# Products behind the attentions' reciprocals on GpSimd, and unused matmuls moved into the pause ahead of the second transposes

**Profiler page.** The page is one execution under the profiler, slowest core; times in us unless marked ns, Lnnn a source line. Parts: engine busy times, 40 slices in busy tenths (PEclk is TensorE's granted clock), DMA queues, the critical chain, the costliest instruction groups (busy, mean ns, idle before and its releaser), DMA issues.

```text
span 802.4 us, 12452 instructions
## 1 busy us (share of the span) xinstructions
PE 730.3 (91%) x4227; PEld 304.7 (38%) x4227; DVE 621.5 (77%) x1638; ACT 409.1 (51%) x819; POOL 82.7 (10%) x230
## 2 busy tenths in 40 slices
PE   5887999999999898989958999999999999987995
PEld 4433222232232234454334444333434344434542
DVE  7764978998989546679986789988779875506798
ACT  4622277788788823211032056457777777771200
POOL 1004022021201100000000404400000000000000
PEclk9896599999999987969988879999999999999898
DMA  4122112310000000000005240543100000000001
GB/s 136 29 57 67 51 48 74 88 35 15 12 12 15 15 7 1 0 13 0 1 0 147 70 104 14 122 120 79 28 8 8 8 9 8 9 20 9 1 0 53
DMA packets 17345, 29.95 MB, mean 37 GB/s; under 512 B 5097, under 2 KB 13561, under 8 KB 16121
## 3 DMA queue, kind: packets, MB, share of 16 engines
q1 hardware_dynamic: 17186, 29.03, 14.3%
q10 hardware_dynamic: 96, 0.13, 0.1%
HBM read 18.25 MB, written 6.16 MB: 30 GB/s over the span
## 4 chain that ended last, share of the span: by engine, by line
PE 62%; DVE 26%; issue 4%; ACT 3%; DMA 3%; SPq 1%; ACTq 0%; DVEq 0%; POOL 0%
PE PS L968 16%; PE PS L951 15%; PE PS L915 14%; DVE X L1316 7%; DVE MX L1422 4%; ACT PR L1070 2%; PE PS L599 2%; PE PS L852 2%; DVE st L1149 1%; PE PS L954 1%; PE PS L765 1%; DVE XN L1159 1%; PE PS L918 1%; DMA XD<-OG 1%; PE PS L612 1%
## 5 line engine op out<-in xcount | busy, mean ns | idle before, releaser
L1422 DVE TENSOR_REDUCE MX<-PS 128x1 f32<-128x512 f32 (+3 forms) x560 | 341.4, 668 | 74.0 <-PE PS L915 36.9
L1070 ACT ACTIVATE PR<-PS 128x512 f32<-128x512 f32 (+3 forms) x640 | 302.8, 539 | 116.7 <-PE PS L954 69.9
L915 PE MATMUL PS<-KSB,QSA 72*128 72x512 bf16 (+3 forms) x640 | 220.2, 368 | 7.3 <-DVE MX L1422 4.5
L951 PE MATMUL PS<-QSA,KSB 75*128 75x512 bf16 (+3 forms) x640 | 217.8, 358 | 6.0 <-ACT PR L1070 5.1
L968 PE MATMUL PS<-PR,V 128*16 128x512 f32 (+3 forms) x1280 | 152.0, 543 | 2.1 <-ACT PR L1070 1.7
L951 PEld LDWEIGHTS PS<-QSA,KSB 75*128 75x128 bf16 x640 | 61.8, 99 | 176.0 <-ACT PR L1070 126.4
L915 PEld LDWEIGHTS PS<-KSB,QSA 72*128 72x128 bf16 x640 | 64.0, 101 | 66.8 <-DVE MX L1422 30.3
L999 ACT ACTIVATE XD<-PS 128x512 f32<-128x512 f32 x24 | 17.6, 764 | 112.9 <-PE PS L612 112.7
L1316 DVE SCALAR_TENSOR_TENSOR X<-PS,SEL,X 128x128 f32<-128x128 f32 x256 | 71.3, 344 | 3.2 <-PE PS L765 1.4
L765 PE MATMUL PS<-We,XD 128*128 128x512 f32 x128 | 66.3, 652 | 3.9 <-DVE X L1316 3.8
L599 PE MATMUL PS<-onesb,identb 128*128 128x512 bf16 x224 | 56.1, 400 | 5.1 <-DVE XD L1468 3.8
(11 more groups left out here) (184 smaller groups left out, 615.7 us busy)
## 6 DMA issues: line engine op xcount, KB each, us to landing
QSA<-scr_q SPq DMA_DIRECT2D x18, 384.0 KB
KSB<-scr_k SPq DMA_DIRECT2D x12, 384.0 KB
XD<-OG SPq DMA_DIRECT2D x124, 32.0 KB
scr_q<-XD SPq DMA_DIRECT2D x24, 128.0 KB, 2.4
QSA<-scr_q SPq DMA_DIRECT2D x12, 192.0 KB
KSB<-scr_k SPq DMA_DIRECT2D x6, 192.0 KB
scr_k<-XN SPq DMA_DIRECT2D x9, 128.0 KB, 2.4
X<-in_L_attn_queries SPq DMA_DIRECT2D x2, 512.0 KB, 4.1
```

The lines of the kernel that those rows point to most:

```text
L915: mm = pe.matmul(dst[:, o:o + w], QS[0:SHIFT_ROW, 2 * b + c, 4 * g + i, s0:s0 + P], KSof(b, t0)[0:SHIFT_ROW, 4 * g + i, tl:tl + w], start= ...
L951: mm = pe.matmul(score_bank(n)[:, 0:CH - off], KSof(b, tt * P)[0:ROWS, 4 * g + i, tl:tl + P], QS[0:ROWS, 2 * b + c, 4 * g + i, off:CH], st ...
L1070: act.activation(PR[:, n % NSLOT, off:CH], score_bank(n)[:, 0:CH - off], ACT.Exp)\
L1422: dve.tensor_reduce(MX[:, u % 2, t0 // CH, st, i0:i0 + nh], bank(m % 4)[:, 0:nh * w].rearrange("p (i t) -> p i t", i=nh), AX, ALU.max)\
```

**Old kernel.**

| | before |
|---|---|
| time, median of 3 | 806.38 us |
| profiled execution / span | 804.16 us / 802.4 us |
| busy: TensorE, VectorE, ScalarE, GpSimd | 730.3, 621.5, 409.1, 82.7 us |
| granted clock, end of first attention, 290 to 295, 295 to 300, 300 to 305, 305 to 310 us | 1.00, 0.88, 0.50, 0.50 |
| granted clock, second transposes of k = 3, 345 to 350, 350 to 355, 355 to 360 us | 0.66, 0.50, 0.50 |
| granted clock, end of second attention, 730 to 735, 735 to 740, 740 to 745, 745 to 750, 750 to 755 us | 1.00, 0.66, 1.00, 0.66, 0.77 |
| second transposes and gates of k = 2 / k = 3 / k = 5 | 302.73 to 308.24 / 349.19 to 354.70 / 748.18 to 752.06 us |

**Task.**

```
x = queries                                    # (2, 1024, 128)
x = x + 0.5 * L0_ffn(layernorm(x))             # k = 0, routed per expert, top half of the tokens
x = x + L0_attn(layernorm(x), keys, values)    # k = 1, 16 heads of 8, 512 keys
x = x + 0.5 * L0_ffn(layernorm(x))             # k = 2
x = x + 0.5 * L1_ffn(layernorm(x))             # k = 3, top 2 of 8 experts per token
x = x + L1_attn(layernorm(x))                  # k = 4, causal, q and k normalised, W_out
x = x + 0.5 * L1_ffn(layernorm(x))             # k = 5

L0_attn: attn = softmax(q k^T / sqrt(8)); return attn v + queries
L1_attn: attn = softmax(masked q k^T / sqrt(8)); return (attn v) W_out
L0_ffn, L1_ffn: gates = softmax(x Wg + b), a selection by them, the experts' products
```

**Modification.** There are two parts. First, the products (and in the last chunk of the first attention the additions to X) that VectorE did behind its reciprocals are issued by GpSimd, piece by piece, each behind a semaphore that the reciprocal raises; VectorE then takes the moments of the last four tiles as GpSimd finishes them. Second, TensorE's 34 unused matmuls ahead of the first transposes of k = 2 become 22, 14 new ones stand between `first(0)` and the second transposes of k = 2, and the 4 ahead of the second transposes of k = 3 become 14 (k = 5 keeps 4).

```diff
@@ GpSimd, PLAN[0]
+                elif step[0] == "F" and step[1:3] == (B - 1, S // CH - 1):
+                    piece = FP * (NCH - 1) + step[3]
+                    cols = slice(piece * P, (piece + 1) * P)
+                    pool.wait_ge(sm("rden0"), piece + 1)
+                    link(pool.tensor_tensor(NUM[:, cols], NUM[:, cols], DEN[:, cols], ALU.mult))
+                    pool.tensor_tensor(Xf[:, cols], Xf[:, cols], NUM[:, cols], ALU.add).then_inc(sm("x_last0"), 1)
@@ GpSimd, PLAN[1]
+                elif step[0] == "F":
+                    piece0 = (2 * step[1] + step[2]) * CH + step[3] * P
+                    cols = slice(piece0, piece0 + P)
+                    finished += 1
+                    pool.wait_ge(sm("rden1"), finished)
+                    pool.tensor_tensor(NUM[:, cols], NUM[:, cols], DEN[:, cols], ALU.mult).then_inc(sm("ctx"), 1)
@@ TensorE, ffn0
                 if k != 0:
-                    keep_clock(34)
+                    keep_clock(22)
                 transpose_x(k, 0)
 ...
                 if k != 0:
                     first(0)
+                    keep_clock(14, 0)
                 transpose_x(k, 1)
@@ TensorE, ffn1
-                keep_clock(4, 6)
+                keep_clock(14 if k == 3 else 4, 6)
                 transpose_x(k, 1)
@@ VectorE, attention
-                        if a == 0 and c < NCH - 1:
-
-                            dve.reciprocal(DEN[:, cols], DEN[:, cols]).then_inc(sm("rden0"), 1)
-                            continue
-                        link(dve.reciprocal(DEN[:, cols], DEN[:, cols]))
-                        if a == 1:
-                            dve.tensor_tensor(NUM[:, cols], NUM[:, cols], DEN[:, cols], ALU.mult).then_inc(sm("ctx"), 1)
-                            continue
-                        link(dve.tensor_tensor(NUM[:, cols], NUM[:, cols], DEN[:, cols], ALU.mult))
-                        tile = X[:, c * CH // P + i, :]
-                        link(dve.tensor_tensor(tile, tile, NUM[:, cols], ALU.add))
-                        if i == FP - 1:
-                            moments(NCH - 1)
+                        dve.reciprocal(DEN[:, cols], DEN[:, cols]).then_inc(sm(f"rden{a}"), 1)
+                        if a == 0 and c == NCH - 1 and i == FP - 1:
+                            for piece in range(FP):
+                                dve.wait_ge(sm("x_last0"), piece + 1)
+                                n = c * CH // P + piece
+                                mark(dve.bn_stats(st6[:, n, :], X[:, n, :]))
                             normalise_tiles(2, J, NT)
```

More of the change, by code:

```diff
@@ L583, in _ @@
                 split_piece(1, i)
-            n = 0
+            finished = 0
             for step in PLAN[1]:
```

**Estimate beforehand.** Outside the attention bodies, a chain alternating between VectorE and TensorE was taken to set the end. Gains of 3.3 + 1.0 + 0.1 = 4.4 us off 806.4 gave 802.0 us, range 796.5 to 806.5.

**After the run.** Faster: a run takes 0.62% less time than it did.

The changed kernel took 800.26 us (median of 9, 798.96 to 801.03) against 803.92 us of the kernel before in 9 runs (802.39 to 811.38): a ratio of 0.9938, 95% interval 0.9919 to 0.9958, which is 5.0 us less. The two medians lie only 3.7 us apart; gains in this document go by the ratios, since the kernel before spreads widely (its median was 804.75 us in 34 further runs and 805.0 us in 23 others). The span of the profiled execution went from 802.4 to 797.2 us.

What follows compares the result with a forecast made beforehand.

Steps and rivals of the forecast that it cites:

- the term for the first attention's end: End of first attention: 2.1 us from GpSimd's product and addition plus 1.2 us net from full clock behind, 3.3 us gained.
- First step: End of first attention: GpSimd's product and addition, 0.45 us per 128 columns, nearly keep the reciprocals' pace; 2.1 us gained.
- Second step: Second transposes of k = 2 and k = 3: moved unused matmuls bring full clock; net 1.2 us and 1.0 us gained.
- Third step: Second attention, earlier chunks: moving products to GpSimd frees VectorE under a busy TensorE; at most 0.3 us back.
- Fourth step: End of second attention: GpSimd's first piece comes about 0.15 us later and nine unused matmuls bind; 0.1 to 0.2 us lost.
- The strongest way to the other side: Added matmuls stay at half clock, delaying both transposes about 2 us each, cancelling GpSimd's gain: 808.5 us; no separate chance given.

**Why the prediction was right in its number and wrong in two of its terms.**

The forecast was 4.4 us less (802.0 us, by a base of 806.4); measured are 5.0 us less, 800.26 us, with an interval of 3.4 to 6.5 us. The direction, the total and the term for the first attention's end held. That the total came out so near is partly luck: 2.2 us were booked for moved matmuls that brought nothing to be seen in the time, while the second attention, booked at 0.1 us, brought about 1.4 us by the traces, and some of the measured gain is found in no stretch.

**The main cause is GpSimd's work, above all at the end of the first attention.** With GpSimd's products and no moved matmul the kernel took 800.11 us, ratio 0.9945 (0.9926 to 0.9964): 4.4 us of the 5.0. With the product and addition of the first attention's last chunk alone it took 802.32 us, ratio 0.9964 (0.994 to 0.9988): 2.9 us.

**First step, held: GpSimd nearly keeps the pace of the reciprocals.** The prediction took 1.27 us for 512 columns, estimated 0.45 us for 128, and drew 2.1 us from it. Measured: 0.46 us for each product and addition, and 8.40 us instead of 10.57 us from the first reciprocal to the first scaling into XN, 2.17 us, the same within 0.02 us in three further kernels with this part. On VectorE reciprocal, product and addition waited for each other, 1.64 us a piece; shared out they run as a pipeline. Its step is GpSimd's pair, about 0.95 us a piece, and not the reciprocal: without products between them the reciprocals followed each other at 0.81 us, where the prediction had 0.95 us, and VectorE waited 0.65 us for the last addition. The last addition ended 4.93 us after the first reciprocal began, where the prediction had about 5.0 us. What followed on VectorE was moved forward in full, since nothing else stood on that chain.

The Trainium skill says on the page "SBUF — State Buffer", in the section "Who interferes with whom", that a VectorE instruction with at most one SBUF input outside the two-port modes does not contend with GpSimd, while one with two SBUF inputs does with a GpSimd instruction that reads SBUF. The traces agree on the first half: the reciprocal, with one input, took 946 ns on average in the kernel before, and 935 ns in the changed kernel, where GpSimd multiplied beside it, and GpSimd's 128-column product took 456 ns. No run here shows the second half.

**Second step, failed: the moved unused matmuls as a gain of 2.2 us.** The prediction gave them 1.2 us in k = 2 and 1.0 us in k = 3. The second of these does not follow from its own terms: 5.5 us against 3.9 us with a delay of 1 us leaves 0.6 us. The 3.9 us was also no full-clock figure, as the granted clock there was 0.66 from 745 to 750 us; at full clock the transposes and gates took 3.24 us. In the trace of the changed kernel they started 0.7 us later in k = 2 and 1.2 us later in k = 3 because of the added matmuls, and the granted clock at the second transposes of k = 2 was 1.00 instead of 0.50. With the wait to VectorE that step went from 6.05 to 4.50 us, and in k = 3 from 6.06 to 4.94 us. But the full clock in k = 2 was not secured by it: with the same matmuls there and 4 in k = 3, another execution had 0.60 from 300 to 305 us and took 5.30 us for the step. The five traces without the moved matmuls have 5.6 to 6.1 us.

As time the moved matmuls are not to be seen. Alone they gave 805.19 us beside 804.75 us, ratio 1.0006 (0.9984 to 1.0028). The full change has the ratio 0.9938 and GpSimd's part alone 0.9945, with overlapping intervals and medians of 800.26 and 800.11 us. A term worked out from one stretch of one trace was carried into the median, while the clock of later stretches is not fixed. One such payback can be read in the changed kernel's own trace: in the expert part of k = 2 two pairs of fp32 matmuls took 1.89 and 1.91 us at 320.95 us, and 1.13 and 1.02 us in the run without moved matmuls, so that the time from the gates of k = 2 to those of k = 3 grew by 0.54 us although 1.1 us was gained at its end. A stretch at a granted clock of 0.66 stood in this expert part in two of the three traces with the moved matmuls and in two of the five without them. Where k = 3 was left with 4 matmuls, the time between the two gates was 46.4 us without such a stretch and 48.1 us with it. So it costs about 1.6 us, and whether the moved matmuls bring it about is open. Where the typical execution loses the rest was not shown.

**Third step, mis-sized: products of earlier chunks in the second attention, "at most 0.3 us".** They are worth 1.7 us at the first finished chunk alone. The prediction held that a busy TensorE hides VectorE there. In that stretch it does not: VectorE waits 2.2 us for a DMA, then owes four reciprocals and the maxima that TensorE waits for. With the products on GpSimd the stretch between two output copies took 23.3 us, and with them on VectorE 25.0 us, both at a granted clock of 1.00 throughout. Over the whole body, from the gates of k = 3 to the attention's last reciprocals, it was 376.75 and 378.83 us; of these 2.1 us some 0.5 us arose ahead of the first product, between the gates and the third output copy, and is not the products' doing. Around the second finished chunk two copies stand 21.2 us apart and around the third 9.3 us, in the changed kernel as in the one before: there nothing is gained, and TensorE does hide VectorE.

**Fourth step, held in kind: the last chunk of the second attention loses a little.** Predicted was 0.1 to 0.2 us; from the first reciprocal to the gates of k = 5 it took 20.09 us with GpSimd multiplying and 19.77 us with VectorE, 0.3 us lost. With GpSimd multiplying, the nine unused matmuls behind the first product took 4.02 us from 728.44 us.

**Sum by the traces of the runs:** 2.2 us at the first attention's end and 1.7 - 0.3 = 1.4 us in and behind the second attention make 3.6 us of the 4.4 us that GpSimd's part measured by itself. The other 0.8 us is found in no stretch, and lies within the interval of that run (2.9 to 6.0 us). The two runs that differ by the second attention's part alone agree with 1.4 us: ratios 0.9945 and 0.9964, which is 1.5 us. The timed run of this part alone, ratio 0.9996 (0.9972 to 1.002), gives less, 0.3 us; its interval reaches to 2.3 us, and its profiled execution had a half-clock stretch over the place. That the two parts are worth more together than one by one is possible, and not shown.

**The strongest way to the other side** was that the clock stays at half through the added matmuls and ends at 808.5 us (by its own terms, 2 us lost twice against GpSimd's 2.2 us, 808.2 us). In none of the three traces with them did it stay at half throughout, and no set of runs with them was slower than the kernel before beyond its interval. In the changed kernel it was 1.00 from 300 to 305 us, and in the run with 4 matmuls in k = 3 it was 0.60, behind fourteen matmuls that had run at full clock.

**What to carry to other kernels.**

A chain of dependent small operations on one engine is shortened by handing every second one to an idle engine, as soon as that engine's time for the rest of a piece is near the first engine's; here 0.95 us beside 0.81 us. GpSimd's products, 1.6 times as long as VectorE's, cost only where somebody waits for one: 0.3 us at the second attention's end. Look for stretches where the busier engine waits for the other, not at the stage's average: one finished chunk of four was worth the whole of the second attention's gain. And do not book clock gains of single stretches as time before a run with that part alone has shown them in the median.

**What the runs showed of the hardware.**

- GpSimd's 128x128 fp32 product took 0.46 us (0.29 us on VectorE), 128x512 1.27 us. Four reciprocals without a wait between them took 3.39 us, with 0.95 us each by itself: about 0.81 us from one to the next.
- The granted clock differs between executions of the same instructions. In the second attention, with TensorE some 88% busy behind VectorE, it fell to half for 10.2 us in two traces and for 3.4 us in one, and not at all in five. From the third to the fifth output copy that was 41.9 us without a fall and 45.6 us with 10.2 us of it, for the same instructions there. At the second transposes of k = 2 the same instructions ran at 1.00 in one execution and at 0.60 in another.
- The kernel before spread over 9.0 us in 9 runs (and over 11.3 us in 34 others), the changed kernel over 2.1 us in 9. With unused matmuls in the second attention the spread was 5.9 us in 12 runs, though the one profiled execution kept the clock up there. What sets the spread stays open.
